# Two-layer graph network: the end of the opening group's attention, the first moments, and the order of high and low products

### What does this kernel compute?

```python
h = relu(layernorm(x))
q, k, v = h @ W_q.T, h @ W_k.T, h @ W_v.T            # 8 heads of 16
scores = einsum('bhid,bhjd->bhij', q, k) / 4 + adj[:, None] * W_e      # masked where adj == 0
x = x + (softmax(scores) @ v) @ W_o.T
h = relu(layernorm(x))
c = relu(bn1(conv1(h)))                              # 1 tap
x_conv = relu(bn2(conv2(c)) + h)                     # 17 taps
s = h @ w_se.T + b_se
A = exp(-dist(s, s)) * adj
x_nmp = A @ relu(h @ w_msg.T + b_msg)
r, z, n = gates(concat(x_conv, x_nmp), h)            # GRU
x = x + (1 - z) * n + z * h
```

### Which lines change?

Three things move, and no operation is added or left out. (1) In the opening, the first score tile of the next group, and its edge addition, its row maximum and its exponentials on the other engines, come behind what ends group 0's attention (the last weighted sums, the output projection, the residual, the second normalisation). The exponentials come in the next step on ScalarE, behind the relus of that step. (2) VectorE takes the moments of the first group ahead of the low halves of W_q and W_k. (3) In the q, k, conv1 and s products and in the odd taps, the products of the moving operand's high half are issued ahead of the wait for its low half; the one with the low half comes last.

```diff
--- before.py
+++ after.py
@@ -560,6 +560,8 @@
                                          ).then_inc(adjT_made, 1)
                 if not opening:
                     hidden(p)
+                if isinstance(t, int) and t == 1:
+                    exp(t, 0)
                 if has(l - 1):
                     groups(act, cand_made, l - 1)
                     nc.scalar.activation(nn[:, :], cand[:, :], ACT.Tanh, bias=vec[:, V_IH + 2:V_IH + 3]
@@ -640,7 +642,8 @@
                     setup(2, 4)
                     values(0)
                     setup(4, SU)
-                exp(p, 0)
+                if not opening:
+                    exp(p, 0)
                 if has(l):
 
                     groups(act, oT_made, l - 1)
@@ -657,12 +660,6 @@
         @block.vector
         def _(dve):
             V_ = nc.vector
-
-            for n in range(2):
-                dve.wait_ge(su_hi, n + 1)
-                V_.scalar_tensor_tensor(qk_lo[:, n], by_feature(ps_t[:, n, :]), HD ** -0.5 if n == 0 else 1.0,
-                                        qk_hi[:, n].bitcast(F32), ALU.mult, ALU.subtract
-                                        ).then_inc(su_done, 1)
 
             def setup(first, last_):
                 for n in range(first, last_):
@@ -723,7 +720,6 @@
                 l, p = t - 1, t + 1
                 first = isinstance(t, int) and t == -2
                 if first:
-                    moments_1(0, 0)
                     normalise_1(0, 0)
                     return
                 opening = isinstance(t, int) and t == 0
@@ -856,7 +852,8 @@
                     V_.tensor_tensor(c2_n[:, :, 2:TAPS:2], c2_n[:, :, 1:TAPS - 1:2], c2_n[:, :, 2:TAPS:2],
                                      ALU.add).then_inc(pairs_summed, 1)
                     setup(FIRST_PAIRS, SU)
-                add_edge(p, 0)
+                if not opening:
+                    add_edge(p, 0)
                 if has(t):
                     groups(dve, av_full, t, G)
                     groups(dve, spread_made, t)
@@ -867,7 +864,8 @@
                     groups(dve, odd_res_made, l)
                     V_.scalar_tensor_tensor(y_halves[:, :, :, 1], ps_pairs, scale12[:, 1:2], odd_res[:, :, :],
                                             ALU.mult, ALU.add).then_inc(y_made, 1)
-                row_max(p, 0)
+                if not opening:
+                    row_max(p, 0)
                 if has(t):
                     groups(dve, wo_full, t)
                     dve.wait_ge(xr_in, t * 16 + 16)
@@ -887,6 +885,9 @@
                     normalise(xn2, x2[:, q], mv2, rstd2, xn2_made)
                 if has(t + 2):
                     normalise_1(t + 2, q)
+                if opening:
+                    add_edge(p, 0)
+                    row_max(p, 0)
                 if has(l):
                     groups(dve, r_tanh_made, l)
                     V_.tensor_scalar(rz[:, 0], rz[:, 0], 0.5, 0.5, ALU.mult, ALU.add).then_inc(r_made, 1)
@@ -895,6 +896,13 @@
                     groups(dve, z_tanh_made, l)
                     V_.tensor_scalar(one_z[:, :], rz[:, 1], -0.5, 0.5, ALU.mult, ALU.add)
                     V_.tensor_scalar(rz[:, 1], rz[:, 1], 0.5, 0.5, ALU.mult, ALU.add).then_inc(z_made, 1)
+
+            moments_1(0, 0)
+            for n in range(2):
+                dve.wait_ge(su_hi, n + 1)
+                V_.scalar_tensor_tensor(qk_lo[:, n], by_feature(ps_t[:, n, :]), HD ** -0.5 if n == 0 else 1.0,
+                                        qk_hi[:, n].bitcast(F32), ALU.mult, ALU.subtract
+                                        ).then_inc(su_done, 1)
 
             run(dve, step)
 
@@ -931,12 +939,13 @@
                         last = nc.tensor.transpose(dst, w, ident[:, :])
                     last.then_inc(su_full, 1)
 
-            def product(dst, pairs):
-
-                ops = [(w, m) for (wh, wl), (mh, ml) in pairs for w, m in ((wh, mh), (wh, ml), (wl, mh))]
-                for i, (w, m) in enumerate(ops):
-                    last = mm(dst, w, m, start=i == 0, stop=i == len(ops) - 1)
-                return last
+            def product(dst, weight, moving, low_made, g):
+
+                (wh, wl), (mh, ml) = weight, moving
+                mm(dst, wh, mh, start=True, stop=False)
+                mm(dst, wl, mh, start=False, stop=False)
+                groups(pe, low_made, g)
+                return mm(dst, wh, ml, start=False, stop=True)
 
             def W(i):
                 return w_hi[:, i, :], w_lo[:, i, :]
@@ -1004,12 +1013,14 @@
 
                     if not has(g):
                         return
-                    groups(pe, hT_lo_made, g)
+                    groups(pe, hT_made, g)
                     if n == 0:
                         groups(pe, qk_lo_made[0], g - 1)
                         groups(pe, cand_made, g - 3)
-                    product(qk_bank(n, g), [(tuple(w[:, n].rearrange("p d h -> p (d h)") for w in (qk_hi, qk_lo)),
-                                        hT_parts)]).then_inc(qk_full[n], 1)
+                    else:
+                        groups(pe, hT_lo_made, g)
+                    product(qk_bank(n, g), tuple(w[:, n].rearrange("p d h -> p (d h)") for w in (qk_hi, qk_lo)),
+                            hT_parts, hT_lo_made, g).then_inc(qk_full[n], 1)
 
                 def taps(dst, blocks, hi, lo, width, first, last_):
 
@@ -1021,9 +1032,16 @@
 
                 def odd_taps():
                     if has(l):
+                        groups(pe, h1_made, l)
+                        blocks = [W_TAP + 2 * k + 1 for k in range(ODD_TAPS)]
+                        for k, block in enumerate(blocks):
+                            for i, w in enumerate((w_hi, w_lo)):
+                                mm(ps_odd, w[:, block, :], h1_hi[:, 1, :, k:k + HALF + 2], start=k + i == 0, stop=False)
                         groups(pe, h1_lo_made, l)
-                        blocks = [W_TAP + 2 * k + 1 for k in range(ODD_TAPS)]
-                        taps(ps_odd, blocks, h1_hi[:, 1], h1_lo[:, 1], HALF + 2, 0, ODD_TAPS).then_inc(odd_full, 1)
+                        for k, block in enumerate(blocks):
+                            last = mm(ps_odd, w_hi[:, block, :], h1_lo[:, 1, :, k:k + HALF + 2],
+                                      start=False, stop=k == ODD_TAPS - 1)
+                        last.then_inc(odd_full, 1)
 
                 def even_taps(first, last_):
                     if has(l):
@@ -1102,11 +1120,11 @@
                     pe.wait_ge(su_done, SU)
                     hidden(p)
                 if has(l):
-                    groups(pe, h2_lo_made, l)
+                    groups(pe, h2_made, l)
                     groups(pe, z_tanh_made, l - 1)
-                    product(ps_conv1, [(W(W_C1), h2T)]).then_inc(conv1_full, 1)
+                    product(ps_conv1, W(W_C1), h2T, h2_lo_made, l).then_inc(conv1_full, 1)
                     groups(pe, adjT_made, l)
-                    product(ps_s3, [(W(W_S), h2T)]).then_inc(s_full, 1)
+                    product(ps_s3, W(W_S), h2T, h2_lo_made, l).then_inc(s_full, 1)
                 if not opening:
                     project(0, p)
                     project(1, p)
@@ -1165,7 +1183,8 @@
                     setup(2, 4)
                     values(0)
                     setup(4, SU)
-                scores(p, 0, 1 - q)
+                if not opening:
+                    scores(p, 0, 1 - q)
                 weigh(2)
                 weigh(3)
                 pair_taps(6, EVEN_TAPS)
```

### What does the profiler show before the change?

One profiled execution on the slowest core, in us unless ns is written; L12 is line 12 of the kernel. 1 busy time (PEld: TensorE's weight loads), 2 busy tenths in 40 slices (PEclk: granted clock), 3 DMA queues, 4 the chain that ended last, 5 costly groups with the idle time before them and its releaser, 6 DMA issues. The chain is left out here.

```text
span 638.2 us, 14923 instructions
## 1 busy us (share of the span) xinstructions
PE 575.8 (90%) x4922; PEld 509.2 (80%) x4922; DVE 466.8 (73%) x964; ACT 478.9 (75%) x1550; POOL 475.0 (74%) x342
## 2 busy tenths in 40 slices
PE   2572799999999999999999999999999999989883
PEld 1452688898989898888889898989888898979682
DVE  2581568887888888788878788887878887875522
ACT  2465386978889696969787897969697978869431
POOL 5948069797979798888969797978889697962233
PEclk9758589999999999999999999999999999999997
DMA  6929163553729182735446281917264453600000
GB/s 186 209 65 189 34 169 65 149 102 124 144 68 196 33 203 60 174 73 160 91 133 126 95 168 33 228 35 193 54 179 85 137 93 107 142 17 19 2 18 16
DMA packets 51532, 69.85 MB, mean 109 GB/s; under 512 B 4537, under 2 KB 38992, under 8 KB 47280
## 3 DMA queue, kind: packets, MB, share of 16 engines
q1 hardware_dynamic: 51504, 69.50, 44.8%
HBM read 48.32 MB, written 20.97 MB: 109 GB/s over the span
## 5 line engine op out<-in xcount | busy, mean ns | idle before, releaser
L533 ACT ACTIVATE prob<-prob,minus_max 128x128 f32<-128x128 f32 x512 | 198.2, 396 | 23.8 <-DVE minus_max L777 23.8
L412 POOL TENSOR_TENSOR prob<-prob,neg 128x1024 f32<-128x1024 f32 x64 | 158.0, 2468 | 5.0
L408 POOL TENSOR_TENSOR prob<-adj_t,we 128x1024 f32<-128x1024 f32 x64 | 124.1, 1940 | 22.4 <-PE ps_t L1058 17.7
L533 ACT ACTIVATION_READ_ACCUMULATOR prob<-prob,minus_max 128x1 f32 x512 | 100.0, 195 | 0.0
L1018 PE MATMUL ps<-h_hi,w_hi 128*128 128x256 f32 (+1 forms) x272 | 81.9, 301 | 6.0 <-POOL h_lo L422 6.0
L777 DVE TENSOR_REDUCE minus_max<-prob 128x8 f32<-128x1024 f32 x64 | 77.7, 1214 | 1.1
L735 DVE TENSOR_TENSOR prob<-ps_s,prob 128x1024 f32<-128x1024 f32 x48 | 57.8, 1203 | 27.8 <-PE ps_s L978 27.7
L1018 PE MATMUL ps<-h_hi,w_lo 128*128 128x256 f32 (+1 forms) x272 | 78.0, 287 | 0.0
L1018 PE MATMUL ps<-h_lo,w_hi 128*128 128x256 f32 (+1 forms) x272 | 77.9, 287 | 0.0
L1058 PE MATMUL ps_t<-ident,prob 128*128 128x128 f32 x512 | 69.0, 278 | 2.0 <-ACT probT L544 2.0
L544 ACT ACTIVATE probT<-ps_t 128x512 f32<-128x512 f32 x128 | 69.0, 596 | 0.1
(11 more groups left out here) (195 smaller groups left out, 1591.1 us busy)
## 6 DMA issues: line engine op xcount, KB each, us to landing
Q<-qk_dram SPq DMA_DIRECT2D x64, 256.0 KB, 4.7
qk_dram<-q_split SPq DMA_DIRECT2D x16, 512.0 KB, 2.8
qk_dram<-k_split SPq DMA_DIRECT2D x16, 512.0 KB, 3.5
K<-qk_dram SPq DMA_DIRECT2D x32, 256.0 KB, 7.0
K<-qk_dram SPq DMA_DIRECT2D x64, 128.0 KB, 7.8
xt<-in_x_dram SPq DMA_DIRECT2D x16, 256.0 KB, 3.5
adj_t<-in_adj_dram SPq DMA_DIRECT2D x16, 256.0 KB, 2.8
xr<-in_x_dram SPq DMA_DIRECT2D x16, 256.0 KB, 2.8
```

The costliest lines, as they stand in the source:

```text
L408: gp.tensor_tensor(prob[:, b], adj_t[:, parity, b].unsqueeze(1).broadcast_to([P, H, P]), we[:, :].unsqueeze(2).broadcast_to([P, H, P]), AL ...
L412: gp.tensor_tensor(prob[:, b], prob[:, b], neg[:, b].unsqueeze(1).broadcast_to([P, H, P]), ALU.add).then_inc(edge_made, 1)
L533: last = nc.scalar.activation(prob[:, b, h], prob[:, b, h], ACT.Exp, bias=minus_max[:, b, h:h + 1], accum_out=sums[:, b, h:h + 1])
```

### How fast was the old version?

| | |
|---|---|
| median of 3 runs | 637.11 us (636.43 to 639.14) |
| the profiled execution's own time, and its span | 639.96 us, 638.2 us |
| busy share of the span: PE, PEld, DVE, ACT, POOL | 90%, 80%, 73%, 75%, 74% |
| granted TensorE clock, mean | 0.958 |
| PE busy, granted clock from 0 to 32.8 us | 13.92 us, 0.88 |
| from 32.8 to 56 us | 14.45 us, 0.73 |
| from 56 to 64 us | 0.90 us, 0.70 |
| from 64 to 73 us | 5.03 us, 0.50 |
| from 73 to 95 us | 21.34 us, 0.77 |
| from 95 to 130 us | 33.77 us, 1.00 |
| from 130 to 600 us | 463.15 us, 1.00 |
| from 600 to 638 us | 23.24 us, 0.88 |
| DMA busy share in the first four slices of 16 us | 0.6, 0.9 or more, 0.2, 0.9 or more |

### Did it help?

The kernel now needs 1.1% less time.

| | before | after |
|---|---|---|
| median of 4 runs | 636.77 us (636.33 to 639.14) | 630.52 us (629.09 to 631.01) |
| the profiled execution's own time, and its span | 639.96 us, 638.2 us | 631.01 us, 629.2 us |
| busy share of the span: PE, PEld, DVE, ACT, POOL | 90%, 80%, 73%, 75%, 74% | 91%, 81%, 72%, 76%, 75% |

The ratio is 0.9891, with an interval of 0.9861 to 0.9921: 5.0 to 8.9 us faster, 6.3 us by the medians. The traced execution of before lay above its median (639.96 us), so the two traces differ by 9.0 us; the timed runs decide how much was gained, the traces only where.

What follows compares the result with a forecast made beforehand. The prediction took TensorE to bound the kernel and summed 5 (loop), 1.5 (last group), 3.5 (opening) and 1.5 us (moments) to 11.5 us, so 637.1 becomes 625.6 us; it predicted 626 us, range 621 to 631.5.

Steps and rivals of the forecast that it cites:

- TensorE bounds the loop, so most of its 6.6 us of waits for low halves go: 5 us.: Loop, 110 to 600 us: issuing high-half products ahead of two low-half waits (4.6 and 2.0 us) should gain 5 us.
- The last groups have the same waits: 1.5 us.: Last group: it has the same two waits for low halves as the loop, and removing them should gain 1.5 us.
- The rest of group 0's attention no longer waits for K: 4.9 us at the transpose of the normalised rows, less 1.4 us for exponentials ahead of the convolution's output, 3.5 us in the end.: Opening: transpose near 68.8 instead of 73.66 us, 4.9 us sooner; ScalarE's moved exponentials take part back, leaving 3.5 us.
- Earlier moments: 1.5 us.: Very start: the first projection's input comes some 1.5 us sooner; 1.5 us gained only if K's copies move too.
- exponentials and new gaps keep TensorE at half clock, 642 us: After 95 us: half clock through half of 35 us costs up to 17 us, about 642 us; chance of slower 0.03.

### Why was the prediction right, and where it missed?

The prediction was 626 us with a range of 621 to 631.5, and faster by over 0.5%. The kernel took 630.52 us, 6.3 us less than before instead of 11.5. One term of four, the largest, was wrong in kind. That the time still lies in the range, 1 us from its slow end, is luck: the range was wide enough to lose this term, and the mechanism behind it was not there.

- **"TensorE bounds the loop, so most of its 6.6 us of waits for low halves go: 5 us."** This step failed. (A low half is the remainder of an operand that is split in two for accuracy; VectorE or GpSimd makes it after ScalarE has made the high half. A mark below is the same instruction of each step, the high half of the second normalisation.) The waits went, and the loop gained nothing: ten steps, from group 2's mark to group 12's, took 348.90 us before and 348.73 us after. In the first half of each step ScalarE has work for 14.6 of 14.7 us, up to the transposed tile of probabilities that the weighted sums of graph 1 need. Before, TensorE and that tile arrived at the same moment; after, TensorE arrives 0.87 us sooner and waits 0.80 us. Two chains of equal length meet there, and the change shortened one. This is the main cause of the shortfall, and three kernels show it. With the high products first and nothing else changed, the ten steps took 348.76 us and the wait of 0.8 us was there. With 0.6 us of ScalarE's work in each step (the relu of the messages) left out of the kernel before, the time stayed, 637.56 beside 637.29 us. With the same work left out of the changed kernel it fell from 630.52 to 622.05 us, at 34.35 us a step.
- **How the profile misled.** TensorE's matmuls showed 463 of 470 us busy in the loop, and ScalarE 389 of 470, and the list of TensorE's waits held no ScalarE row. A chain that arrives just in time shows no wait. The Trainium skill, page "Perfetto Trace Analysis", section "Identifying the Most-Contended Engine", says that matmul busy time is no good measure of how near TensorE is to its roofline, since its instructions are pipelined, and points to the arithmetic done as a share of the peak and to the busy share of the weight loads. The traces agree: weight loads were busy 412 of the same 470 us, and with the high products first and the relu left out the same matmuls of ten steps took 343.49 us instead of 348.90, so a busy share of 463 in 470 was not a full engine. The section "Optimization Strategy" of that page says that the most contended engine can change with the regime; here it does within each step, before the change: ScalarE is busy 14.64 of 14.70 us in the first half and 11.51 of 16.50 us in the second, where TensorE is busy all 16.50.
- **"The last groups have the same waits: 1.5 us."** Right. From group 14's mark to the end of the span it took 71.6 us before, 70.4 after, and 69.7 us with the high products first alone. There no next group keeps ScalarE filled (before, from 610 to 620 us, it is busy 2.28 of 10 us and TensorE 9.45), so TensorE's gain reaches the end. The high products first alone timed at a ratio of 0.9955, 2.9 us (1.4 to 4.3); the 1.9 us lie within that, and no more of it is located.
- **"The rest of group 0's attention no longer waits for K: 4.9 us at the transpose of the normalised rows, less 1.4 us for exponentials ahead of the convolution's output, 3.5 us in the end."** Right in its mechanism. The transpose moved from 73.66 to 66.49 us, 7.2 us; 1.9 us of this came from the first scores being that much earlier, and 5.3 us are left for the move. ScalarE took its part back as forecast: the convolution's output came 5.12 us after group 0's mark before and 6.55 us after it with the moved exponentials, 1.4 us later. What that costs depends on the order of the products. With the move alone TensorE then waited 2.26 us for the low half ahead of the odd taps, from 79 to 83 us its granted clock was 0.57, and from group 0's mark to group 1's it took 39.21 us, 1.0 us more than before. With the high products first TensorE waited 0.96 us there, the clock stayed at 1.00, and the same stretch took 37.85 us. So the order of the products, worthless in the loop, helps here; its size is read from single traces. The move alone timed at 2.5 us (1.0 to 4.1), the two together at 6.9 us (5.0 to 9.0) by the ratio.
- **"Earlier moments: 1.5 us."** Not shown. The moments started 2.4 us sooner and the first projection 2.0 us, but alone they timed at a ratio of 0.9994 (0.9968 to 1.0019), and with them taken out of the whole change the ratio to the kernel before stayed at 0.9891 (by the medians it cost 0.9 us, in ranges that overlap). Whether the arrival of K swallows them stays open.
- **The rival, "exponentials and new gaps keep TensorE at half clock, 642 us".** It did not come. From 71 to 620 us the clock was at 1.00 in the changed kernel; in the trace of before it was back at 1.00 only at about 83 us. Only with the move alone did it fall once more, for some 3 us after 79 us.

### What carries over to other kernels?

Before a wait of the busiest engine is counted as gain, follow that engine to its next meeting with another one, and see how long the other has been working without a pause when it gets there; a chain that arrives just in time is in no list of waits. Take busy shares by halves of a loop step, not over the run. If two chains tie, either one shortened alone brings next to nothing, and both together bring about what the less shortened one was given: here 0.01 us a step with the order of the products alone, 0.08 us with the relu left out alone, and 0.54 us with both, where TensorE was 0.87 us sooner and ScalarE had 0.62 us less to do. At the end of the pipeline, where the other engines were nearly empty, the same new order kept 1.2 to 1.9 us.

### What did the hardware show that I had not expected?

- TensorE's clock in the opening differs between traces and moves the time of later groups. It came back to 1.00 at about 83 us in the trace of before and at about 70 us after, both times while TensorE was busy without a pause. In the kernel with the move alone it was 1.00 from 73 to 79 us, then after a gap of 2.26 us 0.57 on average from 79 to 83 us (1.2 GHz for most of it), then 1.00; after the gap of 0.96 us in the changed kernel it did not fall. The Trainium skill, page "TensorE: Matmul & The Clock Gate", section "Part 1: The HAM clock gate (the "warmup" mystery)", says that the low clock is the default state and that activity lifts it; these rows agree as far as they go.
- What the clock is worth here: from group 0's mark on, the kernel with only the moments moved runs the same instructions as the kernel before, but its clock was back at 1.00 about 3 us after that mark and not 8 us after it. Its odd taps started 7.13 us after the mark instead of 9.30, and group 1's mark came after 35.92 us instead of 38.21.
- Single traces of kernels with nearly the same opening differ by about 2 us ahead of the loop. Group 2's mark stood at 147.90, 147.24 and 145.98 us in three kernels that move neither the scores nor the moments, while the times of ten loop steps agreed within 0.2 us in all kernels that keep ScalarE's work. Differences of the opening need timed runs, those of a loop can be read from one trace.
